# Products of ones in TensorE's waits, one set of statistics in the middle slots, and the last batch routed in six banks

### What does this kernel compute?

```python
h = concat([cls, x @ W + pe])                        # 1025 x 128
h = h + attn(layernorm(h))                           # 8 heads of 16, softmax over 1025 keys
x  = layernorm(h)                                    # the second block reads a normalised stream
x1 = layernorm(x) * ln1_g + ln1_b
x  = x + softmax(q k^T / 4) v @ wo                   # q, k, v from x1
x2 = layernorm(x) * ln2_g + ln2_b
gate_v, gate_i = top_k(softmax(x2 @ wr), 2)          # 64 experts
# rank of each token within its expert over ALL images; a rank of CAP or more is dropped
y  = gelu(buf @ w1[e] + b1[e]) @ w2[e] + b2[e]       # 128 -> 512 -> 128, per expert
h  = h + x + gate-weighted sum of the two rows of y
```

### What does the change do?

- **Products of ones.** `warm(n, bank)` issues n products of a 128x128 matrix of ones with 512 columns of ones in bf16, whose result nobody reads: 40 at the start, some behind each piece of the prologue (134 in all), and 3, 28, 3, 20 and 24 of them in the last image's work. In the last slot, where no further maxima are due, `fill` puts a product with no reader in each of their 48 places.
- **One set of statistics.** In middle slots stat1 and norm0 go. From the statistics of the first block's output both scales are worked out on GpSimd (`norm_both`): ScalarE writes `N` straight from `hb`, and GpSimd writes the normalised stream into `G` with two operations over 128x1152.
- **Steps.** Normalisations go one chunk at a time (n1 to n8, n0). In middle slots the pieces from n1 to cc move ahead by the table `EARLY`. The order of projections is q0, k0, q1, k1 everywhere. Values lag two steps behind their scores (`LAG`), and ScalarE takes psV one step later.
- **Denominators** become the 17th column of values (`Ux`, `Ut`): one addition in place of two.
- **The last image** no longer goes through psX alone: transposed values, output products, transposed x2, logits and ranks have banks of their own, in two parts (five chunks, four chunks); VectorE reads logits and ranks from PSUM, does most of the layer norm's chain, and adds up the one-hots; GpSimd's running sums become products that accumulate in one bank. GpSimd issues ten scatters of the image before, does one power, and then the other eight. SP loads the first two experts' up weights ahead of the scatters' end.

```diff
+LAG = 2
+WARM = {"start": 40, "e0": 2, "e1": 40, "nt0": 2, "nt1": 2, "q0": 4, "k0": 4, "q1": 4, "k1": 4, "ntc": 1, "qc": 4,
+        "vc": 1, "v0": 2, "v1": 2, "cq0": 2, "cq1": 18, "pt": 1, "co": 1}
 STEP = {
-    "stat0a": 7, "stat0b": 8, "stat0c": 9, "norm0a": 13, "norm0b": 14, "norm0c": 15,
-    "e0": 14, "e1": 15, "stat1a": 16, "stat1b": 17, "stat1c": 18, "norm1a": 22, "norm1b": 23, "norm1c": 25,
-    "nt0": 24, "nt1": 26, "q0": 28, "q1": 29, "k0": 31, "k1": 32, "ntc": 34, "qc": 36, "ck": 38,
+    "stat0a": 7, "stat0b": 8, "stat0c": 9,
+    "e0": 14, "e1": 15, "stat1a": 16, "stat1b": 17, "stat1c": 18,
+    "n1": 22, "n2": 22, "n3": 22, "n4": 23, "n5": 23, "n6": 24, "n7": 24, "n8": 25, "n0": 26,
+    "nt0": 24, "nt1": 26, "q0": 28, "k0": 29, "q1": 31, "k1": 32, "ntc": 34, "qc": 36, "ck": 38,
...
+EARLY = {                                            # slots k = 1 and 2
+    "n1": 13, "n2": 14, "n3": 15, "n4": 16, "n5": 17, "n6": 18, "n7": 20, "n8": 21, "n0": 22,
+    "nt0": 18, "q0": 20, "k0": 22, "nt1": 23, "q1": 26, "k1": 29, "ntc": 30, "qc": 31, "ck": 34, "cc": 36,
+}
...
@@ SP, behind the attention
             sp.wait_ge(s["attended"], 1)
+            for i in range(2):
+                load_up(i, i)
             sp.wait_ge(s["scat"], 16 * B * NT * TOPK)
...
@@ TensorE
+            def warm(count, bank):
+                for _ in range(count):
+                    pe_.matmul(bank, ones_bf[:, :], ones_bf[:, :].unsqueeze(1).broadcast_to([P, 4, P]), start=True,
+                               stop=True)
+            def fill(n, h, c, i):
...
+                pe_.matmul(ps[:, 3 + u % 3, :], qst[half, 0, c * P:(c + 1) * P],
+                           kst[half, 0, 512 * i:512 * i + 512], start=True, stop=True).then_inc(s["lf"], 1)
...
-                        if c >= 1:
-                            values(n, w, h, c - 1)
+                        if c >= LAG:
+                            values(n, w, h, c - LAG)
...
             for name in EMBED + PREPARE:
                 prepare(z, name)
+                warm(WARM.get(name, 0), ps[:, 0, :])
...
@@ TensorE, the last image: banks 0 to 5
+            warm(28, psX[:, :])
+            pe_.wait_ge(s["lx"], 1)
+            tokens_to_columns(range(1, 5), 0)
+            tokens_to_columns((0,), 3)
+            pe_.wait_ge(s["la"], 2)
+            logits(range(1, 5), 2)
...
+            warm(20, psX[:, :])
+            pe_.wait_ge(s["lohs"], 1)
+            pe_.matmul(rest, ones_bf[:, :], before.broadcast_to([P, NC, E]), start=True, stop=False)
+            for c in range(NC):
+                pe_.matmul(rest[:, c:, :], ones_bf[:, :], ohs[:, c:c + 1, :].broadcast_to([P, NC - c, E]),
+                           start=False, stop=False)
...
             pe_.wait_ge(s["attended"], 1)
+            pe_.wait_ge(s["near"], 1)
+            warm(24, psX[:, :])
...
@@ VectorE, per head
-                dve.tensor_tensor(U[:, w, :, h, :].rearrange("p (j i) e -> p j i e", i=2), v4[:, :, :, 0:C],
-                                  Ut[:, :, h, :].rearrange("p (j i) e -> p j i e", i=2), ALU.add)
-                dve.tensor_tensor(den[:, w, :, h].rearrange("p (j i) -> p j i", i=2), v4[:, :, :, C],
-                                  pck[:, h, :].rearrange("p (j i) -> p j i", i=2), ALU.add).then_inc(s["xfree"], 1)
+                dve.tensor_tensor(Ux[:, :, :].rearrange("p (j i) e -> p j i e", i=2), v4[:, :, :, 0:C + 1],
+                                  Ut[:, :, h, :].rearrange("p (j i) e -> p j i e", i=2), ALU.add).then_inc(s["xfree"], 1)
...
@@ GpSimd
+            def norm_both(z):
+                pool.wait_ge(s["st"], 2 * z.n + 2)
...
+                link(pool.tensor_tensor(v[4], v[1], k[0], ALU.pow))
+                link(pool.tensor_tensor(v[7], v[6], v[4], ALU.mult))
+                pool.tensor_tensor(v[3], v[7], k[4], ALU.mult).then_inc(s["ln"], 2)
+                link(pool.tensor_tensor(v[5], v[2], k[0], ALU.pow))
+                link(pool.tensor_tensor(G[:, w], hb[:, w], v[6].unsqueeze(2).broadcast_to([P, NT, D]), ALU.subtract))
+                pool.tensor_tensor(G[:, w], G[:, w], v[5].unsqueeze(2).broadcast_to([P, NT, D]), ALU.mult
+                                   ).then_inc(s["normg"], 1)
...
@@ GpSimd, behind the attention
-            norm(4 * B - 1)
-            pool.wait_ge(s["x2"], B)
+            pool.wait_ge(s["lvar"], 1)
+            pool.tensor_tensor(sm[:, 4, :], sm[:, 0, :], consts[:, 0, :], ALU.pow).then_inc(s["lpow"], 1)
+            scatter(B - 2, some=range(5, NT), first=False)
+            pool.wait_ge(s["lx"], 2)
             pool.tensor_tensor(G[:, 1], G[:, 1], hb[:, 1], ALU.add).then_inc(s["res"], 1)
-            running(B - 1)
-            ranks(B - 1, Outside(2 * B).turn("posb"))
-            scatter(B - 1)
+            scatter(B - 1, x2z, some=range(NT - 2), last=False)
+            pool.sem_inc(s["near"], 1)
+            scatter(B - 1, x2z, some=range(NT - 2, NT), first=False)
```

More of the change, by code:

```diff
@@ new lines, in _ @@
+            for i in range(2):
+                mm = pe_.transpose(ps[:, 0, i * P:(i + 1) * P], avs[:, 1, i * P:(i + 1) * P], ident[:, :])
+            mm.then_inc(s["lp"], 1)
+            pe_.wait_ge(s["lf"], 3 * U_HEAD)
+            pe_.matmul(ps[0:1, 3, 0:D], clc[:, 1:2], wo[:, 1, :], start=True, stop=True).then_inc(s["lp"], 1)
+            warm(3, psX[:, :])
+            pe_.wait_ge(s["ctx"], last * H)
+            for i in range(2):
+                for c in range(4):
+                    mm = pe_.transpose(ps[:, 1 + i, c * P:(c + 1) * P],
+                                       U[:, 1, 4 * i + c, :, :].rearrange("p h c -> p (h c)"), ident[:, :])
+                mm.then_inc(s["lp"], 1)
@@ new lines, in _, with tokens_to_columns @@
+            for i in range(2):
+                pe_.wait_ge(s["lc" if i else "la"], 1)
+                for c in range(4):
+                    mm = pe_.matmul(ps[:, 4 + i, c * P:(c + 1) * P], ctxT[:, 1 + 4 * i + c, :], wo[:, 1, :],
+                                    start=True, stop=True)
+                mm.then_inc(s["lp"], 1)
+            def tokens_to_columns(chunks, bank):
+                for i, c in enumerate(chunks):
+                    mm = pe_.transpose(ps[:, bank, i * P:(i + 1) * P], xz[:, c, :], ident[:, :])
+                mm.then_inc(s["lp"], 1)
@@ new lines, in logits @@
+            def logits(chunks, bank):
+                for i, c in enumerate(chunks):
+                    mm = pe_.matmul(ps[:, bank, i * E:(i + 1) * E], ctxT[:, c, :], wrt[:, :], start=True, stop=True)
+                mm.then_inc(s["lp"], 1)
+            warm(28, psX[:, :])
[4 more added lines that the diff above has]
+            logits(range(1, 5), 2)
+            pe_.wait_ge(s["la"], 3)
@@ new lines, in _ @@
+            logits((0,), 4)
+            warm(3, psX[:, :])
+            pe_.wait_ge(s["lx"], 2)
+            tokens_to_columns(range(5, NT), 1)
+            pe_.wait_ge(s["la"], 4)
+            logits(range(5, NT), 3)
+            warm(20, psX[:, :])
+            pe_.wait_ge(s["oh"], B - 1)
+            pe_.wait_ge(s["lohs"], 1)
+            before = run[:, NT:NT + 1, :]
+            rest = ps[:, 5, :].rearrange("p (c e) -> p c e", e=E)
+            pe_.matmul(rest, ones_bf[:, :], before.broadcast_to([P, NC, E]), start=True, stop=False)
@@ L955, in statistics @@
                 if part == 2:
-                    ins.then_inc(s["st"], 1)
+                    ins.then_inc(s["st"], 2 if both else 1)
             def prepare(z, name, link):
@@ new lines, in _ @@
+            dve.wait_ge(s["normn"], NT * z.n)
+            dve.wait_ge(s["lacc"], 1)
+            dve.bn_stats(st[:, 0, :], row[:, 0, :])
+            for i in range(2):
+                dve.wait_ge(s["lp"], LP["o%d" % i])
+                cs = slice(1 + 4 * i, 5 + 4 * i)
+                dve.tensor_tensor(row[:, cs, :], columns[i], row[:, cs, :], ALU.add).then_inc(s["lacc"], 1)
+                dve.wait_ge(s["lacc"], 2 + i)
+                for c in range(1 + 4 * i, 5 + 4 * i):
+                    ins = dve.bn_stats(st[:, c, :], row[:, c, :])
@@ L1402, in pool_slot @@
                 if z.prev and z.k in (3, 0):
-                    scatter(2 * z.pair if z.k == 3 else 2 * z.pair - 1)
+                    if z.nxt:
+                        scatter(2 * z.pair if z.k == 3 else 2 * z.pair - 1)
+                    else:
+                        scatter(B - 2, some=range(5), last=False)
                     if z.k == 0:
```

329 lines of the change are left out of this document (222 added, 107 removed).

### Where does the old version spend its time?

How to read it: one execution, slowest core, us unless ns; L and a number is a source line. 1 busy time by engine, 2 the same in 40 slices (tenths; PEclk the granted TensorE clock), 3 DMA queues, 4 the chain that set the end, 5 groups by cost and what they waited for, 6 DMA issues and landing times. The chain is left out here.

```text
span 2687.1 us, 60087 instructions
## 1 busy us (share of the span) xinstructions
PE 2320.4 (86%) x17992; PEld 1258.4 (47%) x17992; DVE 1968.6 (73%) x4809; ACT 1617.2 (60%) x3289; POOL 812.5 (30%) x1230
## 2 busy tenths in 40 slices
PE   3879999988889999898999998989999269999992
PEld 2334333343434344343333343434333169999992
DVE  2768788888878787888788887878786236656555
ACT  1257777666677777676777666677778024344340
POOL 2032110316130112524110315230112545565562
PEclk9989999999999999999999999999899579999996
DMA  1344212121213112221202121302110234344446
GB/s 38 71 149 127 45 22 46 28 48 46 48 27 54 32 34 47 45 45 28 49 18 48 31 47 34 53 14 42 25 26 3 58 101 123 120 138 125 131 138 217
DMA packets 116566, 169.45 MB, mean 63 GB/s; under 512 B 32231, under 2 KB 68203, under 8 KB 116288
## 3 DMA queue, kind: packets, MB, share of 16 engines
q1 hardware_dynamic: 95488, 130.37, 21.0%
q0 software_dynamic: 20800, 35.68, 4.0%
HBM read 70.61 MB, written 60.99 MB: 49 GB/s over the span
## 5 line engine op out<-in xcount | busy, mean ns | idle before, releaser
L917 DVE TENSOR_REDUCE mxu<-ps 128x1 f32<-128x512 f32 x2048 | 1334.4, 682 | 336.7 <-PE ps L482 325.4
L845 ACT ACTIVATE pr<-ps 128x512 f32<-128x512 f32 x2048 | 1114.2, 594 | 384.7 <-PE ps L499 366.2
L482 PE MATMUL ps<-kst,qst 64*128 64x512 f32 x2048 | 817.6, 475 | 36.4 <-DVE mxu L917 11.8
L499 PE MATMUL ps<-qst,kst 64*128 64x512 f32 x2048 | 818.7, 469 | 17.6 <-ACT pr L845 17.4
L509 PE MATMUL psV<-pr,vt 128*32 128x256 f32 x8192 | 681.2, 405 | 6.2 <-ACT avs L754 3.9
L482 PEld LDWEIGHTS ps<-kst,qst 64*128 64x128 f32 x2048 | 336.1, 193 | 384.1 <-DVE mxu L917 276.0
L499 PEld LDWEIGHTS ps<-qst,kst 64*128 64x128 f32 x2048 | 334.1, 191 | 37.1 <-ACT pr L845 34.8
L509 PEld LDWEIGHTS psV<-pr,vt 128*32 128x32 f32 x8192 | 166.0, 110 | 367.1 <-issue 239.0
L1338 POOL TENSOR_TENSOR Ut<-vcb,pck 128x128 f32<-128x128 f32 x128 | 51.4, 409 | 852.4 <-ACT pck L738 841.9
L1423 POOL DMA_INDIRECT shares<-hb,oidx x256 | 256.8, 1003 | 82.6 <-issue 82.6
L711 PE MATMUL ps<-ctxT,pr 128*128 128x128 f32 x2048 | 240.7, 276 | 0.8 <-DMA ctxT<-in_w 0.4
(11 more groups left out here) (231 smaller groups left out, 2628.1 us busy)
## 6 DMA issues: line engine op xcount, KB each, us to landing
slots_in<-zero POOLq DMA_DIRECT2D x64, 264.0 KB, 4.7
N<-slots_in SPq DMA_DIRECT2D x64, 264.0 KB
qst<-qh SPq DMA_DIRECT2D x256, 64.0 KB
kst<-kh SPq DMA_DIRECT2D x256, 64.0 KB
nT<-in_w SPq DMA_DIRECT2D x64, 256.0 KB, 2.8
ctxT<-in_w SPq DMA_DIRECT2D x64, 256.0 KB
shares<-zero POOLq DMA_DIRECT2D x36, 256.0 KB, 2.6
qst<-ql SPq DMA_DIRECT2D x128, 64.0 KB
```

The lines of the kernel that those rows point to most:

```text
L482: pe_.matmul(ps[:, 3 + u % 3, :], qst[half, h // 2, c * P:(c + 1) * P], kst[half, h // 2, 512 * i:512 * i + 512], start=True, stop=True).t ...
L499: pe_.matmul(ps[:, u % 3, :], kst[half, h // 2, c * P:(c + 1) * P], qst[half, h // 2, 512 * i:512 * i + 512], start=True, stop=True).then_ ...
L845: act.activation(pr[:, t % 4, 512 * i:512 * i + 512], ps[:, (2 * t + i) % 3, :], ACT.Exp, scale=SCALE).then_inc(s["exp"], 1)
L917: dve.tensor_reduce(mxu[:, w, h, c, i:i + 1], ps[:, 3 + u % 3, :], AX_X, ALU.max).then_inc(s["p1u"], 1)
```

### What were the times without the change?

| | us |
|---|---|
| runs | 2698.5, 2702.34, 2691.1; median 2698.5 |
| profiled execution | 2688.88, its span 2687.1 |
| prologue, to the first maxima | 0 to 82.28 |
| 48 maxima ahead of the first slot | 82.28 to 114.80 |
| sixteen slots | 114.80 to about 2081.9 |
| last image finished and routed, to its first scatter | 2081.9 to 2143.96 |
| its scatters, to the first product of the experts | 2143.96 to 2170.77 |
| experts and output | 2170.77 to 2687.1 |

### Faster or slower?

The edit saved 2.8% of the run time.

The changed kernel takes 2621.2 us (2619.6 to 2623.4) beside 2696.9 for the kernel before: a ratio of 0.972, 95% interval 0.9698 to 0.9743. The forecast was 2604. The profiled execution took 2620.0 us with a span of 2618.2, 68.9 less than before: 9.5 of it ahead of the first slot, 33.8 in the slots, 24.3 from the end of the attention to the first scatter, 1.3 behind. First the busy times by stretch of the changed kernel, as in the earlier trace rows (prologue, head, a middle slot, its steps 13 to 39, the last batch), and last the first expert's.

The account below looks back on a forecast made before the run. Four stages in a row, the attention bound by TensorE, prologue and last routing serial chains at low clock, the head by VectorE. Terms -12 - 48 - 6 - 26 - 2 = -94 us gave 2604 us against the median 2698.5; range 2565 to 2648.

Parts of the forecast that it names:

- Prologue: Work ahead of the head of maxima: dummy products raise TensorE's clock and shorten its products, -12 us, ends -13 and +11.
- Middle slots: Eight attention slots: removed and respread work in steps 13 to 39 saves 6 us each, -48 us, ends 2 and 9 each.
- ScalarE's 3.9: Steps 13 to 39 of a middle slot: normalisations spread to one a step save 3.9 us of ScalarE-bound time.
- 1.4 saved: Middle slot: spacing the projections cuts TensorE's 2.1 us of waits for the one bank psX, 1.4 us saved a slot.
- The clock, taken at 0.7: Middle slot, steps 13 to 39: less time lost to TensorE's low clock, 0 to 3.3 us, taken as 0.7.
- No clock drop at their start: Sign to look for afterwards: steps 13 to 39 of a middle slot take some 48 us without a clock drop at their start.
- rival 1: GpSimd's wide operations collide with VectorE's in middle slots, 4.2 us a slot in place of 0.5: 2635 us, chance 0.14.
- All slots: Values two steps behind, one VectorE operation fewer, single normalisations: 0.75 us in each of eight outer slots, -6 us, ends +6 and -14.
- Last batch: Routing from the attention's end up to the first expert: shorter VectorE waits for statistics, logits and ranks, -26 us, ends -20 and -30.
- x2 to the indices: Last batch's routing, 18.7 us from x2 to the indices: working in two parts makes it 10.4, so -8.3 us.
- First expert: Its first products, some ten, run 0.24 us apart in place of 0.43 if dummies raise the clock: -2 us, 0 to -3.
- Hidden behind the last four scatters: 24 dummy products ahead of the expert's work run during the last four scatters and may have raised the clock.

Follow-up runs that it names:

- kernel 1: The changed kernel with none of its products of ones in the prologue, the last batch or ahead of the first expert: 2630.8 us, ratio 0.9767 to the kernel before.
- kernel 4: The changed kernel with all work of the middle slots put back at the steps of the outer slots (`EARLY` emptied): 2606.3 us, ratio 0.9667 to the kernel before.
- kernel 8: The changed kernel with middle-slot work at the outer slots' steps and GpSimd's first wide operation waiting for head 4's class key: 2601.3 us, ratio 0.9683.
- kernel 11: The changed kernel with middle-slot work at the outer slots' steps, timed again beside the unaltered changed kernel on one chip: 2605.3 us, 19.2 less.
- kernel 12: The changed kernel with middle-slot work at the outer slots' steps, GpSimd's wide work behind head 4's class key, and ones behind the attention retimed: 2604.2 us, ratio 0.9665.
- kernel 3: The changed kernel with value products one step behind the scores in place of two: 2622.8 us, ratio 0.9737 to the kernel before.
- kernel 7: The changed kernel with ones behind the attention retimed: 44 and 17 for 28 and 20, the 24 awaiting the fourteenth scatter's landing: 2616.7 us, ratio 0.9725.

### Why was the prediction right, and where it was wrong?

The sign, the order of the stages and the range held; the forecast itself was 17 us too low, and the steps that missed are these, against the profiled executions (-68.9 measured, -94 forecast; the medians are 75.7 us apart, as the execution profiled before stands 8.0 us below the median of its runs and the one after 1.2).

- **Prologue: -9.5 for -12.** The mechanism is shown by kernel 1. The term was mis-sized: the clock did not stay up. It fell again behind the wait for the tokens (the second embedding took 2.07 us, and the 40 ones behind it 10.86 in place of the 9.6 estimated) and once more within ck (its products go from 0.11 to 0.21 us apart at 52.6 us). The clock over the prologue is 0.87. The head gave nothing back, as forecast.
- **Middle slots: -4.0 each for -6.** The sum would have fitted the old steps (-5.6 to -6.6 in kernels 4, 8, 11 and 12), but not by its own terms. ScalarE, VectorE and psX were to save 6.3 us of waiting less 1.0, which is 5.3; TensorE's idle time fell by 2.7, and by 3.5 with the busy time that the clock does not explain. The trace says where it was short. ScalarE's 3.9 was mis-sized: TensorE's waits for its exponentials and normalisations fall from 22.4 to 5.4 us in the eight slots, 2.1 each. The step "1.4 saved" on psX failed outright: its waits for the split of a projection (`ql`, `kl`) are 16.0 us before and 16.9 after. The pairs k1-ntc, k0-nt1 and q1 with the turn of the values still wait, 0.84, 0.63 and 0.58 us a slot, 2.05 against the 2.1 named:

```profile
PE psX L578 <- DVE kl L1107: 6.7, 8, 0.9
PE psX L575 <- DVE kl L1107: 5.0, 8, 0.7
PE psX L556 <- DVE ql L1107: 4.6, 8, 0.6
```

  And waits for the maxima of VectorE, which no term had, grow from 7.2 to 11.7. The clock, taken at 0.7 in a range of 0 to 3.3, was worth some 0.5 here and 2.0 to 3.4 with the old steps (75.1 less the low time of kernels 12 and 11, times 0.45, over eight slots): the new steps gave most of it away behind ck. "No clock drop at their start" came true in six slots of eight; the drop now stands at the end of the stretch.
- **Collisions, rival 1.** They came, once in six of eight slots at 1.6 to 1.8 us, where half of one was charged, and on class keys alone (divisions in middle slots take 0.29 us at most); but the price was wrong the other way, as TensorE did not wait. The Trainium skill, "SBUF — State Buffer", section "SBUF: two separate sides", has the two exclude each other, and by that the trace agrees (1.76 us in place of 0.16); what such a stand costs is read from the idle time of the engine that bounds the stretch, and in the middle slots it was nothing. In the last batch VectorE's own chain bounds, and there it costs: 0.9 us of `rt` in the changed kernel, 2.4 of the one-hots in kernel 7.
- **All slots: -1.4 for -6.** The term of 0.75 us in each outer slot failed: the values' second step is worth nothing (kernel 3), as "the next score product waits for nearly the same one" already said. The fills cost nothing: the last slot is 99.7 us before and 99.6 after.
- **Last batch: -24.3 to the first scatter for -26.** Statistics -14.2 for -13.6; one-hots to reduction -5.9 for -6.5; the rest behind it -0.5. Between them "x2 to the indices" gave 3.7 in place of 8.3: VectorE waits 1.74 and 2.90 us for logits at the low level, and the wide addition of GpSimd held rt for 1.05 us. The low clock was put at 1.1 us for the whole part, and that is the term that missed: in kernel 12, at a clock of 1.00, x2 to the indices takes 10.7 us, where 10.4 had been worked out and the changed kernel needs 15.0, and the first scatter comes 3.6 us sooner than in the changed kernel.
- **First expert: 0 for -2.** "Hidden behind the last four scatters" was the wrong step. TensorE was released at 2082.5 us, when five of the fourteen scatters ahead of the semaphore's increment had been issued, and then had 13.2 us without work. With the ones in time (kernel 12) the stretch from the first transposition to the first expert's second layer is 10.5 in place of 11.2 us: there were 0.8 us to be had, not 2, since TensorE waits 1.6 us for VectorE ahead of the second transposition and the clock falls again.

### What carries over to other kernels?

Split a stretch's gain into the bounding engine's idle time and its busy time, and put the time at the low clock beside both. Among the changed kernels TensorE's busy time followed the low time at 0.45 us for each us, and no wait explained it; between the kernel before and the changed one the low time explains 3.9 of 10.7 us. Behind thin products the clock fell in most slots here, and it did so at the step to which they were moved; when work is moved, ask what stands around them. Products that are to hold the clock must end just ahead of the work they serve, so they are timed by what releases that work (kernel 12). A collision of VectorE and GpSimd costs where VectorE's chain is waited for, as in the last batch, and cost nothing that shows in the middle slots.

### What was not expected of the hardware?

- A semaphore increment behind 14 indirect DMAs on GpSimd's queue was seen by TensorE at 2082.5 us, 10.7 us before the fourteenth was issued (2076.4 + 13 x 1.29 = 2093.2).
- Two executions of one kernel differ by some 9 us (spans 2607.8 and 2599.0, kernels 4 and 11), and the middle slots, 917.9 and 910.2, carry most of it, by their time at the low clock.
